# Cross-attention and expert layer: context loads issued by GpSimd, transposed data used later, a reordered opening

### What does this kernel compute?

```python
def _L0_xattn_ref(x, cond, wq, bq, wkv, bkv, wp, bp):
    q = _qdq(x) @ _qdq(wq).T + bq          # _qdq: round to int8 steps per row
    kv = cond @ wkv.T + bkv
    k, v = jnp.split(kv, 2, axis=-1)       # then 16 heads of 32
    attn = softmax(einsum('bnhd,bmhd->bhnm', q, k) / sqrt(32))
    o = einsum('bhnm,bmhd->bnhd', attn, v)
    return _qdq(o) @ _qdq(wp).T + bp
x = x + _L0_xattn_ref(_layernorm(x), ctx, ...)
x = x + _L0_ffn_ref(_layernorm(x), ...)    # gate, top 2 of 8, silu(h0) * h1, wo, weighted sum
```

### What does the change do?

GpSimd issues every context load, each right behind the subtraction that frees its buffer; before, SyncE issued all but the first four. The gate job moves from slot 12 to 16 of its chain and the query projection from 82 to 85, while the transposing DMAs stay. Context slots of the later sequences become evenly spaced. In the opening the token statistics come ahead of the small biases, whose broadcast rows are loaded later; the first sequence's inverse deviation is made on VectorE; three of four first query projections come after the values; the last context range comes earlier; the out weight is quantized inside unit 0, in pieces, with its integers in the `xn_parts` buffers.

```diff
-FIRST_ORDER = [("k", 0), ("k", 1), ("k", 2), ("v", 0), ("v", 1), ("k", 3), ("v", 2), ("v", 3)]
-FIRST_JOBS = [28, 31, 34, 37, 39, 43, 45, 47]
-FIRST_QUERIES = [29, 36, 38, 40]
-FIRST_CONTEXT = [10, 16, 26, 40]
+FIRST_ORDER = [("k", 0), ("k", 1), ("k", 2), ("v", 0), ("k", 3), ("v", 1), ("v", 2), ("v", 3)]
+FIRST_JOBS = [28, 31, 34, 37, 39, 42, 44, 46]
+FIRST_QUERIES = [29, 48, 50, 52]
+FIRST_CONTEXT = [10, 16, 24, 30]
-NORM_SLOTS = dict(centre=0, high=1, low=2, xn_flip=4, xn_store=6, gate=12)
+NORM_SLOTS = dict(centre=0, high=1, low=2, xn_flip=4, xn_store=6, gate=16)
-            self.put("q_scales", b, 0, at + (34 if main else 20))
+            self.put("q_scales", b, 0, at + (31 if main else 20))
-                self.put("q_centre", b, m, at + (24 + 2 * m if main else 13))
-                self.put("q_amax", b, m, at + (27 + 2 * m if main else 18))
+                self.put("q_centre", b, m, at + (21 + 2 * m if main else 13))
+                self.put("q_amax", b, m, at + (24 + 2 * m if main else 18))
-                self.put("q_project", b, kb, at + (82 + 6 * kb if main else FIRST_QUERIES[kb]))
+                self.put("q_project", b, kb, at + (85 + 6 * kb if main else FIRST_QUERIES[kb]))
-                    at = (NBLK * b - 2) * SLOTS + (12, 19, 25, 31)[r] + (0, 2, 3, 5)[c] if b else FIRST + FIRST_CONTEXT[r]
+                    at = (NBLK * b - 2) * SLOTS + 13 + 7 * r + (0, 2, 3, 5)[c] if b else FIRST + FIRST_CONTEXT[r]
-        for name, x in (("small", 5), ("wq_scale", 11), ...
-                        ("wp_scale", 48), ("wp_ints", 50), ("wp_row", 50)):
+        for name, x in (("small", 24), ("wq_scale", 11), ...
+        for c in range(CC):
+            self.put("wp_amax", 0, c, 7 + c)
+            self.put("wp_scaled", 0, c, 13 + c)
+        for name, x in (("wp_inverse", 12), ("wp_round", 18), ("wp_row", 22)):
+            self.put(name, 0, 0, x)
         for half in range(2):
-            self.put("wp_turn", 0, half, FIRST + 52 + half)
+            self.put("wp_ints", 0, half, 20 + half)
+            self.put("wp_turn", 0, half, 26 + 4 * half)
...
+        w_q[1] = [t["xn_parts"][half][:, :, :].bitcast(BF16) for half in range(2)]
...
                 for b, n in plan.at("context_load", s):
-                    if b or n >= CC:
-                        load_context(sp, b, n, ctx_in)
...
-            act.dma_start(t["gate_raw"][:, :, :], ...).then_inc(rows_in, 16)
-            act.dma_start(t["bv_row"][:, :], ...).then_inc(rows_in, 16)
-            act.dma_start(t["bp_row"][:, :], ...).then_inc(rows_in, 16)
+            act.dma_start(t["gate_raw"][:, :, :], ...).then_inc(biases_in, 16)
...
                 for _ in plan.at("kv_high_v", s):
                     split_high(1)
+                    act.dma_start(t["bv_row"][:, :], ...).then_inc(rows_in, 16)
+                    act.dma_start(t["bp_row"][:, :], ...).then_inc(rows_in, 16)
...
-                for _ in plan.at("wp_scale", s):
-                    weight_scale(1, wp_raw, wp_in, wp_rounded)
+                for _, c in plan.at("wp_amax", s):
+                    ...
+                for _ in plan.at("wp_inverse", s):
+                    ...
+                for _, c in plan.at("wp_scaled", s):
+                    ...
+                for _ in plan.at("wp_round", s):
+                    dve.tensor_scalar(wp_raw[:, :, :], wp_raw[:, :, :], -QMAX, ROUND, ALU.max,
+                                      ALU.add).then_inc(wp_rounded, 1)
...
-                    guess_inverse(t["q_mv"][:, :, 1], t["q_var"][:, :], t["q_rstd"][:, :]).then_inc(q_measured, 1)
+                    guess = guess_inverse(t["q_mv"][:, :, 1], t["q_var"][:, :], t["q_rstd"][:, :])
+                    if b >= 1:
+                        guess.then_inc(q_measured, 1)
+                    else:
+                        ...
+                        last.then_inc(q_first_rooted, 1)
...
                 for b, n in plan.at("context", s):
-                    if b >= 1 or n >= CC:
-                        context_low(pool, b, n)
+                    context_low(pool, b, n)
+                    ahead = b * 4 * CC + n + NRAW
+                    if ahead < B * 4 * CC:
+                        load_context(pool, ahead // (4 * CC), ahead % (4 * CC), ctx_in)
```

More of the change, by code:

```diff
@@ L239, in __init__ @@
             self.put("queries", v, 0, (v - 1) * SLOTS + 16 if v else FIRST + 35)
-        for name, x in (("small", 5), ("wq_scale", 11), ("wq_ints", 19), ("wq_turn", 20), ("wq_copy", 27), ("sx_turn", 21),
-                        ("sx_copy", 26), ("kv_high_k", 17), ("kv_low_k", 25), ("kv_high_v", 30), ("kv_low_v", 33),
-                        ("wp_scale", 48), ("wp_ints", 50), ("wp_row", 50)):
+        for name, x in (("small", 24), ("wq_scale", 11), ("wq_ints", 19), ("wq_turn", 20), ("wq_copy", 27), ("sx_turn", 21),
+                        ("sx_copy", 26), ("kv_high_k", 17), ("kv_low_k", 25), ("kv_high_v", 30), ("kv_low_v", 33)):
             self.put(name, 0, 0, FIRST + x)
+        for c in range(CC):
[3 more added lines that the diff above has]
+            self.put(name, 0, 0, x)
         for half in range(2):
-            self.put("wp_turn", 0, half, FIRST + 52 + half)
+            self.put("wp_ints", 0, half, 20 + half)
+            self.put("wp_turn", 0, half, 26 + 4 * half)
         self.work, self.bank, self.turn, self.finish = {}, {}, {}, {}
@@ L320, in attention_pass @@
         o_flipped, xn_flipped, xq_flipped = sem("a_o_flipped"), [sem(f"a_xn_flipped{n}") for n in range(2)], sem("a_xq_flipped")
+        kv_in_v, q_first_rooted = sem("a_kv_in_v"), sem("a_q_first_rooted")
         kv_raw = t["p"]
@@ L325, in attention_pass, with wait_rooted @@
                for n in range(2)]
+        w_q[1] = [t["xn_parts"][half][:, :, :].bitcast(BF16) for half in range(2)]
         wq_ps = t["ps_s"][0][:, :].bitcast(BF16).rearrange("p (c o) -> p c o", c=CC)
+        def wait_rooted(eng, b):
+            if b == 0:
+                eng.wait_ge(q_first_rooted, 1)
+            else:
+                eng.wait_ge(q_rooted, b)
         def high_of(kind, u, r):
@@ L410, in _ @@
                                 sp.dma_start(kv_raw[c][:, part * C:(part + 1) * C],
-                                             t["wkv_t"][c * P:(c + 1) * P, part * C:(part + 1) * C]).then_inc(kv_in, 16)
+                                             t["wkv_t"][c * P:(c + 1) * P, part * C:(part + 1) * C]).then_inc((kv_in, kv_in_v)[part], 16)
                 for u, h in plan.at("stack", s):
@@ L734, in split_high @@
                 for c in range(CC):
-                    act.wait_ge(kv_in, 16 * (part * CC + c + 1))
+                    act.wait_ge((kv_in, kv_in_v)[part], 16 * CC)
                     act.mul(t["wkv"][:, 0, c, part * C:(part + 1) * C], kv_raw[c][:, part * C:(part + 1) * C],
@@ L747, in _ @@
                 act.dma_start(t["bq"][:, :], t["bq_in"].rearrange("(k p) -> p k", p=P)).then_inc(biases_in, 16)
-            act.dma_start(t["gate_raw"][:, :, :], t["w_gate"].rearrange("(c p) e -> p c e", p=P)).then_inc(rows_in, 16)
-            act.dma_start(t["bv_row"][:, :], t["bkv"][C:2 * C][None, :].to_broadcast([P, C])).then_inc(rows_in, 16)
-            act.dma_start(t["bp_row"][:, :], t["bp"][None, :].to_broadcast([P, C])).then_inc(rows_in, 16)
+            act.dma_start(t["gate_raw"][:, :, :], t["w_gate"].rearrange("(c p) e -> p c e", p=P)).then_inc(biases_in, 16)
             for s in range(FIRST, END):
@@ L755, in _ @@
                     split_high(1)
+                    act.dma_start(t["bv_row"][:, :], t["bkv"][C:2 * C][None, :].to_broadcast([P, C])).then_inc(rows_in, 16)
+                    act.dma_start(t["bp_row"][:, :], t["bp"][None, :].to_broadcast([P, C])).then_inc(rows_in, 16)
                 for _ in plan.at("wq_ints", s):
                     weight_ints(0, wq_raw, wq_rounded, wq_ints)
-                for _ in plan.at("wp_ints", s):
-                    weight_ints(1, wp_raw, wp_rounded, wp_ints)
+                for _, half in plan.at("wp_ints", s):
+                    act.wait_ge(wp_rounded, 1)
+                    act.activation(w_q[1][half], wp_raw[:, 2 * half:2 * half + 2, :], ACT.Identity,
+                                   bias=t["unround"][:, 0:1]).then_inc(wp_ints, 1)
                 if s > LAG and (s - LAG) % GROUPS == 0 and s <= LAST + LAG:
@@ L770, in _ @@
                 for b, m in plan.at("q_centre", s):
-                    act.wait_ge(q_rooted, b + 1)
+                    wait_rooted(act, b)
                     act.activation(t["xm"][:, m, :], t["xm"][:, m, :], ACT.Identity,
@@ L827, in _ @@
                     act.wait_ge(centred, i + 1)
+                    if i < 2:
+                        wait_matmuls(act, ("wp_turn", 0, 1))
                     if i >= 2:
@@ L899, in weight_scale @@
                                              ALU.min)
[L900 to L906, removed]
+                done(dve.tensor_copy(t["sq"][:, :], scale))
```

(55 more changed lines are left out.)

### What did one profiled run look like?

The page is one execution under the profiler, slowest core; times in us unless marked ns, Lnnn a source line. Parts: engine busy times, 40 slices in busy tenths (PEclk is TensorE's granted clock), DMA queues, the critical chain, the costliest instruction groups (busy, mean ns, idle before and its releaser), DMA issues. The chain is left out here.

```text
span 2108.4 us, 59313 instructions
## 1 busy us (share of the span) xinstructions
PE 1801.6 (85%) x24326; PEld 1242.2 (59%) x24326; DVE 1747.6 (83%) x2319; ACT 1343.5 (64%) x1933; POOL 869.4 (41%) x727
## 2 busy tenths in 40 slices
PE   2699898999988998999989899989996216999996
PEld 1577676676656675666666666767774103555553
DVE  4699899899988998899989899989997495666665
ACT  4478677786876786778768776877776332333322
POOL 2123422653372346226422652362234202676766
PEclk9899999999999999999999999999997557999998
DMA  4313332433434243534343432334221254567785
GB/s 160 112 35 84 86 90 58 124 100 86 90 100 120 58 103 95 115 65 123 94 100 67 122 105 73 93 104 96 72 69 52 86 159 147 183 197 223 239 263 184
DMA packets 211951, 238.94 MB, mean 113 GB/s; under 512 B 93221, under 2 KB 146469, under 8 KB 211681
## 3 DMA queue, kind: packets, MB, share of 16 engines
q1 hardware_dynamic: 187792, 178.96, 31.5%
q0 software_dynamic: 22016, 55.60, 8.6%
q10 hardware_dynamic: 1872, 0.55, 0.1%
HBM read 130.32 MB, written 70.79 MB: 95 GB/s over the span
## 5 line engine op out<-in xcount | busy, mean ns | idle before, releaser
L856 DVE TENSOR_TENSOR a_p_low<-a_p 128x1024 f16<-128x1024 f32 (+1 forms) x896 | 1096.2, 1250 | 113.5 <-ACT a_p L690 105.9
L690 ACT ACTIVATE a_p<-ps_s 128x1024 f32<-128x1024 f32 (+1 forms) x896 | 860.7, 965 | 288.7 <-PE ps_s L487 278.6
L487 PE MATMUL ps_s<-a_q_stack,a_k_stack 96*128 96x512 f16 (+1 forms) x1664 | 519.0, 387 | 4.7 <-DMA a_k_stack<-a_k_parts 3.7
L613 PE MATMUL ps_o<-a_v,a_p 128*128 128x65 f16 (+1 forms) x6656 | 451.4, 195 | 61.2 <-ACT a_o_sums L718 29.2
L613 PEld LDWEIGHTS ps_o<-a_v,a_p 128*128 128x128 bf16 (+1 forms) x6656 | 359.1, 99 | 161.3 <-issue 51.8
L613 PE MATMUL ps_o<-a_v,a_p_low 128*128 128x65 f16 (+1 forms) x6656 | 451.3, 195 | 0.6 <-issue 0.6
L524 PEld LDWEIGHTS ps_p<-wkv,a_ctx 128*128 128x128 f16 x4992 | 325.4, 99 | 117.9 <-issue 11.2
L524 PE MATMUL ps_p<-wkv,a_ctx 128*128 128x128 f16 x4992 | 368.1, 221 | 5.1 <-DVE a_k_parts L862 2.1
L506 PE MATMUL ps_p<-a_ctx,wkv 128*128 128x384 f16 (+2 forms) x1536 | 356.3, 339 | 18.0 <-POOL a_ctx L384 8.5
L613 PEld LDWEIGHTS ps_o<-a_v,a_p_low 128*128 128x128 f16 (+1 forms) x6656 | 320.7, 99 | 0.0
L384 POOL TENSOR_TENSOR a_ctx<-a_ctx_raw,a_ctx 128x384 f16<-128x384 f32 (+2 forms) x124 | 217.0, 1765 | 132.7 <-ACT a_ctx L731 132.5
(11 more groups left out here) (230 smaller groups left out, 1940.1 us busy)
## 6 DMA issues: line engine op xcount, KB each, us to landing
a_k_stack<-a_k_parts SPq DMA_DIRECT2D x378, 80.0 KB, 2.1
d_ys<-f_y SPq DMA_DIRECT2D x71, 256.0 KB
a_ctx_raw<-in_ctx_dram SPq DMA_DIRECT2D x64, 192.0 KB, 2.7
a_q_stack<-d_q_t SPq DMA_DIRECT2D x96, 128.0 KB, 3.3
a_xm<-in_x_dram SPq DMA_DIRECT2D x8, 1024.0 KB, 5.8
d_q_t<-a_q_parts SPq DMA_DIRECT2D x32, 256.0 KB, 2.8
d_q_full<-a_xm SPq DMA_DIRECT2D x32, 256.0 KB, 2.8
a_x_in<-in_x_dram SPq DMA_DIRECT2D x32, 256.0 KB, 3.1
```

Of the source, the lines that this page charges most:

```text
L487: mm = pe.matmul(t["ps_s"][s % 2][0:r, n * N:(n + 1) * N], t["k_stack"][v % 2][0:TERMS * DH, j, kt * P:kt * P + r], t["q_stack"][v % 2][0: ...
L613: mm = pe.matmul(t["ps_o"][:, q * VC:(q + 1) * VC], part[0:r, n * N + q * P:n * N + (q + 1) * P], val, start=(g == 0 and n == 0 and low == ...
L690: act.activation(t["p"][s % NP][0:r, 0:len(tiles) * N], t["ps_s"][s % 2][0:r, 0:len(tiles) * N], ACT.Exp, scale=float(DH) ** -0.5 / WSCALE ...
L856: dve.tensor_tensor(t["p_low"][s % NP][0:r, 0:n], full, high, ALU.subtract).then_inc(lows, 1)
```

### How long did it take before?

| | before |
|---|---|
| median of 3 runs | 2101.29 us (2099.3 to 2104.05) |
| profiled execution, its time / span | 2110.13 us / 2108.4 us |
| TensorE busy (matmuls) | 1801.6 us, 85% |
| VectorE busy | 1747.6 us, 83% |
| ScalarE busy | 1343.5 us, 64% |
| GpSimd busy | 869.4 us, 41% |
| mean granted clock of TensorE | 0.939 |

### Did it help?

Run time went down by 2.2%.

The changed kernel takes 2055.49 us (median of 4 runs, 2053.46 to 2057.82) against 2102.19 us before: ratio 0.9779, 95% interval 0.9762 to 0.9796, or 46.5 us less. The profiled execution took 2056.21 us, its span is 2054.5 us. The next fence is the windows view of the changed kernel over the stretch of the earlier trace rows: VectorE rose from 364.54 to 377.07 us of 400, TensorE from 365.75 to 372.25, and the mean granted clock of TensorE from 0.97 to 0.98.

A forecast was written before the change was run, and what follows sets the result against it. TensorE and VectorE, almost abreast at 365.75 and 364.54 of 400 us, were taken as the bound, TensorE's stops being little made up. Savings of 32 + 8 + 19 - 7 = 52 us gave 2049 us, 8 in 10 between 2025 and 2080.

The forecast's parts named there:

- 32 us for waits for transposed data: Attention pass: using transposed rows three and four slots later and an unblocked SyncE queue save 32 of 40 us.
- 8 us for context loads that come in time: ScalarE's 47.2 us of waits for context loads: loads start once their buffer is free, 8 us saved.
- 19 us for the opening: Before the first scores: out weight 8 us, idling for last context range 6, token statistics 5; 19 us saved together.
- 7 us back for the out weight in unit 0: VectorE pays most of the out weight again inside the nearly full unit 0: 7 us lost.
- the query's 21.4: TensorE's query projection waits 21.4 us in all for its transposed tokens; use three slots later exceeds the longest wait.
- the gate's 19.1 us: TensorE's gate waits 19.1 us in all for transposed normed rows; use four slots later exceeds the longest wait.
- The other side: GpSimd issues 124 more loads; half come 1 us late, adding 62 us: 2119 us; slower given chance 0.04.

### Why was the prediction right in its time, and where its account fails?

The forecast was 2049 us, between 2025 and 2080; the kernel takes 2055.49. Its sum was 32 us for waits for transposed data, 8 us for context loads that come in time, 19 us for the opening, and 7 us back for the out weight in unit 0. The 32 us were most of two waits (the query's 21.4 and the gate's 19.1 us) and were put down to two cures at once, later use and a SyncE program that no longer stands still in context loads; which cure does what was not said.

- **The main cause is the change to the context loads, and their term was mis-sized.** Evenly spaced context slots and loads issued by GpSimd, and nothing else, took the kernel before to a ratio of 0.9872, 27 us of the 46.5. The forecast had counted 8 of the 47.2 us that ScalarE waited for these loads, and nothing for the spacing. TensorE felt the waits as stops of its own: 22.6 us in all stood in the trace as "issue", the seven longest, 20.2 us together, each about 1.5 us after the start of a context copy that had waited. With SyncE issuing the loads again and all else as changed, they were 26.9 us and the kernel took 2081.77 us, some 22 us more by the ratios.
- **Spacing and issuer share these 27 us, and the shares depend on the order.** With the loads on SyncE and the old slots of use, even spacing (with the query centring three slots earlier) was worth some 14 us beside the opening; GpSimd's issuing added some 9 us to that (0.9872 to 0.9828), but 22 us where the later use was in.
- **The later use alone was worth 0 to 10 us.** With it put back alone the kernel took 2066.84 us, some 10 us more; with the loads on SyncE it won nothing. The query's 21.4 us didn't need it: its transpositions went out 7.6 to 9.8 us after their data, in the one followed step by step behind a context load that waited 6 us for its buffer and twelve key-stack copies that took 8.72 us. With the loads off SyncE 0.2 us of this wait were left at the old slot. The gate's 19.1 us did belong to the slot: 18.6 us were back with the old one.
- **That the sum came out so near is in part luck.** Loads and later use together were forecast at 40 us and won some 37. But the waits named were priced at about four fifths of their length, and the stops under "issue" were left out: TensorE stood 21.4 + 19.1 + 22.6 = 63.1 us for the three, and what was counted too high made up for what was not seen.
- **Stops gave back less than their sum, since others took their place.** TensorE waited for VectorE to empty projection banks for 11.6 us before and 45.2 us in the changed kernel, where VectorE is busy 377.07 of 400 us. With the loads on SyncE this exchange was complete: 21.4 us of waits for data gone with the later use, 22.1 us more behind VectorE, no time won. What makes VectorE late there was not tried.
- **The opening was about right: 12 us net forecast, 13 measured alone** (ratio 0.9939, interval 0.9922 to 0.9957). Scores start 18.6 us earlier, as forecast, but exponentials only 14.7 us earlier, since a query job on ScalarE waited 3.49 us for a store. In the changed kernel's profile the end of unit 0 is then 2.2 us earlier than before, with the opening alone 8.2 us. Part of this goes with the issuer: in three pairs of kernels that differ in it (one of them in the spacing too), the first scores came 2.3 to 3.9 us later where GpSimd issues the loads (72.33 us against 68.45 with the loads alone put back on SyncE). These are single profiles, and why is not shown.
- **The out weight was right:** 8 us saved and 7 paid back were forecast. With it put back into the opening the first exponential came 8.5 us later, unit 0 was 6.9 us shorter, and the ratio is the same 0.9779.
- **The other side did not come.** GpSimd's loads were to be late; ScalarE's wait for them is gone from the list. From issue to landing (the last number, median in us) a load of 192 KB takes longer there than on SyncE, one of 160.5 KB less long:

```profile
a_ctx_raw<-in_ctx_dram SPq DMA_DIRECT2D x64, 192.0 KB, 2.7
...
a_ctx_raw<-in_ctx_dram SPq DMA_DIRECT2D x32, 160.5 KB, 3.3
```
```profile
a_ctx_raw<-in_ctx_dram POOLq DMA_DIRECT2D x64, 192.0 KB, 3.4
...
a_ctx_raw<-in_ctx_dram POOLq DMA_DIRECT2D x32, 160.5 KB, 2.5
```

The Trainium skill, page "DMA: Bandwidth & Descriptors", section "Issuing engine by pattern", gives simple loads to SyncE and calls its path generally the faster one. The landing times above agree with the second for one size and not for the other, and the 22 us that were lost with the loads back on SyncE go against the first for this kernel. The same page, section "Issuing engines are not separate DMA queues", says that issuing from several engines saves only issue time, usually small beside the DMA. Here it was not small: twelve copies held SyncE for 8.72 us, and a wait for a buffer held it for 6 us more.

### What carries over to other kernels?

When a transfer lands late, read the issuing engine's own timeline before moving its consumer: what stands ahead of the issue, a wait for a buffer or a row of issues, may be the cause, and removing it can cure other transfers behind it (here the query's, but not the gate's). A wait on an engine that looks slack (ScalarE, 47.2 us) is to be followed to the bottleneck, where it can stand under another name, and stops in one stretch are to be priced together. Here the new issuer's loads sit right behind the instruction that frees their buffer, so that they wait for nothing else; no other place was tried.

### What was not expected of the hardware?

A stop of TensorE can cost more than its length. In the kernel before, after a stop of 3.28 us, the granted clock was at the lower of its two levels (1.2 of 2.4 GHz) for a time: 0.50 from 410 to 416 us, 1.00 from 416 to 420, 0.70 as the mean of the window below. Four matmuls took 1.87 us there against 1.03 us for four like them a little later.

```profile
410.00:420.00 10.00, 9.91 (x100) 6.16 (x101) 7.59 (x9) 6.61 (x11) 3.58 (x4) 0.70 0.34 98
```
```profile
410.09 1.87 PE L595 MATMUL ps_p<-a_xq_t,wq_t 128*128 128x512 bf16 x4 [3.28 <-DMA a_xq_t<-a_xq]
...
423.83 1.03 PE L595 MATMUL ps_p<-a_xq_t,wq_t 128*128 128x512 bf16 x4
```

Over the span the mean clock rose from 0.939 to 0.951 and TensorE's busy time fell from 1801.6 to 1778.5 us; that is 23 of the 54 us between the two profiled spans. The main VectorE operation went the other way: from 130 to 1560 us one of its larger shape (128x1024) took 1330 ns on average before, 1369 after, and 1372 with the loads back on SyncE, so GpSimd's issuing does not explain it. In the traces it goes with the spacing of the context slots: 1330 and 1338 ns in the two kernels with the old slots, 1358 to 1378 in the six with even ones; why is not shown. The row of the changed kernel, with both shapes in its mean:

```profile
L871 DVE TENSOR_TENSOR a_p_low<-a_p 128x1024 f16<-128x1024 f32 x866 | 1086.7, 1284 | 69.7 <-ACT a_p L701 62.9 <-DVE a_o_mul L1052 0.3
```
